# Interleaved batch-norm statistics of two rows, and one power of six columns a turn in an experts' loop

**Trace summary.** How to read it: one execution, slowest core, us unless ns; L and a number is a source line. 1 busy time by engine, 2 the same in 40 slices (tenths; PEclk the granted TensorE clock), 3 DMA queues, 4 the chain that set the end, 5 groups by cost and what they waited for, 6 DMA issues and landing times.

```text
span 462.9 us, 9478 instructions
## 1 busy us (share of the span) xinstructions
PE 400.7 (87%) x3339; PEld 279.4 (60%) x3339; DVE 271.9 (59%) x686; ACT 202.9 (44%) x413; POOL 128.4 (28%) x185
## 2 busy tenths in 40 slices
PE   5999999999999998879899999999978399767630
PEld 5799999999999996443344444444544144555420
DVE  0554434445443447479799999992795300688860
ACT  2323243333334331681287877777211100777640
POOL 7820000000000002362111111110620472368885
PEclk9899999999999999899999999999999599999855
DMA  6841110111111700079622223331000124500000
GB/s 160 326 36 31 30 31 0 29 29 29 29 29 32 239 3 1 11 181 315 235 55 67 58 61 72 71 72 25 1 1 0 46 104 138 152 7 30 30 24 5
DMA packets 36203, 32.35 MB, mean 70 GB/s; under 512 B 8450, under 2 KB 31586, under 8 KB 35661
## 3 DMA queue, kind: packets, MB, share of 16 engines
q1 hardware_dynamic: 34700, 28.77, 22.8%
q0 software_dynamic: 1472, 3.18, 1.9%
HBM read 18.49 MB, written 13.84 MB: 70 GB/s over the span
## 4 chain that ended last, share of the span: by engine, by line
PE 65%; POOL 12%; DVE 11%; issue 4%; DMA 3%; ACT 3%; POOLq 0%; SPq 0%; ACTq 0%; DVEq 0%
PE PS L839 8%; PE PS L910 5%; PE PS L690 5%; PE PS L709 5%; PE PS L714 5%; PE PS L676 5%; PE PS L727 4%; PE PS L733 4%; PE PS L823 4%; POOL sorted_rows L596 3%; POOL out L618 3%; PE PS L851 2%; POOL RSX L607 2%; PE PS L846 2%; POOL RS L613 2%
## 5 line engine op out<-in xcount | busy, mean ns | idle before, releaser
L1043 ACT ACTIVATE ARENA<-PS 128x512 f32<-128x512 f32 (+1 forms) x96 | 58.0, 604 | 122.8 <-PE PS L690 42.6
L1154 ACT ACTIVATE PT<-PS 128x512 f32<-128x512 f32 x128 | 69.8, 601 | 37.7 <-PE PS L910 37.4
L1368 DVE TENSOR_REDUCE NM<-PS 128x4 f32<-128x1024 f32 x66 | 78.1, 1211 | 3.7 <-PE PS L823 2.9
L851 PE MATMUL PS<-XT,IDN 128*128 128x512 f32 (+1 forms) x116 | 53.5, 600 | 7.4 <-issue 7.4
L525 POOL TENSOR_SCALAR VE<-MV 128x4 f32<-128x4 f32 x4 | 0.9, 230 | 156.5 <-DVE MV L1311 156.5
L839 PE MATMUL PS<-PT,VS 128*32 128x256 f32 x512 | 40.9, 391 | 0.0
L851 PEld LDWEIGHTS PS<-XT,IDN 128*128 128x128 f32 x116 | 21.5, 197 | 30.0 <-issue 29.5
L1269 DVE TENSOR_TENSOR ARENA<-PS,IDN 128x512 f32<-128x512 f32 x24 | 16.6, 691 | 38.2 <-PE PS L714 38.2
L910 PE MATMUL PS<-STK 51*128 51x256 bf16 x256 | 36.0, 272 | 1.5 <-ACT PT L1154 0.5
L1278 DVE COPY ARENA<-PS 128x512 f32<-128x512 f32 x22 | 15.2, 691 | 26.8 <-PE PS L733 26.8
L1264 DVE TENSOR_TENSOR ARENA<-PS,MASK 128x512 f32<-128x512 f32 x24 | 15.6, 686 | 23.6 <-PE PS L701 23.5
(11 more groups left out here) (209 smaller groups left out, 750.1 us busy)
## 6 DMA issues: line engine op xcount, KB each, us to landing
ARENA<-in_lw SPq DMA_DIRECT2D x12, 321.0 KB
STK<-key_rows SPq DMA_DIRECT2D x18, 192.0 KB, 3.4
STK<-query_rows SPq DMA_DIRECT2D x18, 192.0 KB, 3.8
sorted_rows<-VS SPq DMA_DIRECT2D x2, 1430.0 KB, 7.7
ARENA<-sorted_rows SPq DMA_DIRECT2D x11, 260.0 KB, 2.8
key_rows<-ARENA SPq DMA_DIRECT2D x6, 384.0 KB, 7.3
query_rows<-ARENA SPq DMA_DIRECT2D x6, 384.0 KB, 8.6
W<-in_w SPq DMA_DIRECT2D x2, 1024.0 KB, 6.1
```

The costliest lines, as they stand in the source:

```text
L851: mm(PS[:, 4, 0:width], IDN[:], XTF[:, 0:width], start=True, stop=True)
L1043: copy = lambda out, in_: nc.scalar.activation(out, in_, ACT.Copy)
L1154: nc.scalar.activation(PT[:, (2 * j + k) % 4], PS[:, 4 + k, :].rearrange("p (h t) -> p h t", h=2), ACT.Exp).then_inc(s_exp, 1)
L1368: nc.vector.tensor_reduce(NM[:, slot, j // 4, :, h:h + 2, j % 2], PS[:, 2 * (j % 2):2 * (j % 2) + 2, :].rearrange("p g (h t) -> p g h t", ...
```

**Timings so far.**

- median of 3 runs: 466.57 us (466.33 to 467.96)
- the profiled execution: 464.76 us, span 462.9 us
- busy, share of the span: TensorE 87%, VectorE 59%, ScalarE 44%, POOL 28%
- chain that ended last, by engine: TensorE 65%, POOL 12%, VectorE 11%, issue 4%, DMA 3%, ScalarE 3%
- experts' loop: from the first hidden statistics at 391.2 us to the end

**Reference program.**

```python
def _layernorm(x, eps=1e-05):
    m = jnp.mean(x, axis=-1, keepdims=True)
    v = jnp.var(x, axis=-1, keepdims=True)
    return (x - m) / jnp.sqrt(v + eps)

x = _layernorm(x + attention_layers(x))              # 128 columns
...
x = _ln(src + attn, n1_g, n1_b)                      # 128 columns
def expert(W1, B1, G, Bt, W2, B2, rsc):
    hh = xr @ W1 + B1                                # 256 columns
    hh = gelu(_ln(hh, G, Bt))
    return (hh @ W2 + B2) * rsc + xr
moe = outs[chosen expert] * jnp.sum(wts)
f = _ln(x + moe, n2_g, n2_b)                         # 128 columns
...
x = _layernorm(x + f)                                # 128 columns
```

**Modification.**

`bn_stats` gives six numbers: count, mean and sum of squared deviations of the elements at even places, and the same of those at odd places. The change hands it two rows interleaved (`"p k c -> p c k"`), so that one instruction gives mean and squared sum of both rows, and there is no `bn_aggr`; the variance is the squared sum times 1/C (or 1/F), taken in the instruction that adds eps. This is done in all norms. In the experts' loop the six columns of a turn (hidden of pair i+1, block of pair i-3, sum of pair i-1) share one power on POOL; the addition of eps for the sum is moved to VectorE; the second half of the sum (`block_sum`) and all behind it (last norm, output rows, scatter) come one turn later, so the loop has one turn more, and the output tile `FT` has 5 buffers in place of 4.

```diff
-NFT, NLD = 4, 2
+NFT, NLD = 5, 2
+MEA, SQ = 1, 2
...
+        def stage_columns(i):
+            return slice(0 if i + 1 < NPAIR else 2, 6 if 0 <= i - 1 < NPAIR else 4)
...
@@ POOL, norms ahead of the loop
-                nc.gpsimd.tensor_scalar(VE[:, t], MV[:, t, 1], EPS, None, ALU.add).then_inc(s_ve, 1)
+                nc.gpsimd.tensor_scalar(VE[:, t], MV[:, t, SQ], 1.0 / C, EPS, ALU.mult, ALU.add).then_inc(s_ve, 1)
...
@@ POOL, experts' loop
-            def hidden_and_block_rstd(i):
-                u = i % 2
+            def rstds(i):
+                u, k = i % 2, stage_columns(i)
+                if 0 <= i - 3:
+                    pool.wait_ge(s_mv4, i - 2)
+                    nc.gpsimd.tensor_scalar(VE6[:, u, 2:4], MV6[:, u, 2:4, SQ], 1.0 / C, EPS, ALU.mult, ALU.add).then_inc(s_vel, 1)
                 if i + 1 < NPAIR:
                     pool.wait_ge(s_mvx, i + 2)
-                if i >= 2:
-                    pool.wait_ge(s_mv4, i - 1)
-                k = slice(0 if i + 1 < NPAIR else 2, 4 if i >= 2 else 2)
-                nc.gpsimd.tensor_scalar(VEX[:, u, k], MVX[:, u, k, 1], EPS, None, ALU.add).then_inc(s_vex, 1)
-                pool.wait_ge(s_vex, i + 2)
-                nc.gpsimd.tensor_tensor(RSX[:, u, k], VEX[:, u, k], NH[:, k], ALU.pow).then_inc(s_rsx, 1)
-
-            def sum_rstd(m):
-                pool.wait_ge(s_mv3, m + 1)
-                nc.gpsimd.tensor_tensor(VE3[:, m % 2], MV3[:, m % 2, :, 1], XS[:, m, :, CEPS], ALU.add).then_inc(s_ve3, 1)
-                pool.wait_ge(s_ve3, m + 1)
-                nc.gpsimd.tensor_tensor(RS3[:, m % 2], VE3[:, m % 2], NH[:, 0:2], ALU.pow).then_inc(s_rs3, 1)
+                    nc.gpsimd.tensor_scalar(VE6[:, u, 0:2], MV6[:, u, 0:2, SQ], 1.0 / F, EPS, ALU.mult, ALU.add).then_inc(s_vex, 1)
+                    pool.wait_ge(s_vex, i + 2)
+                if 0 <= i - 3:
+                    pool.wait_ge(s_vel, i - 2)
+                if 0 <= i - 1 < NPAIR:
+                    pool.wait_ge(s_ve6, i)
+                nc.gpsimd.tensor_tensor(RS6[:, i % 2, k], VE6[:, i % 2, k], NH[:, k], ALU.pow).then_inc(s_rs6, 1)
...
-            for i in range(-1, NPAIR + 2):
-                hidden_and_block_rstd(i)
-                if 0 <= i - 1 < NPAIR:
-                    sum_rstd(i - 1)
-                if 0 <= i - 3 < NPAIR:
-                    scatter_rows(i - 3)
+            for i in range(-1, NPAIR + 3):
+                rstds(i)
+                if 0 <= i - 4 < NPAIR:
+                    scatter_rows(i - 4)
             scatter_rows(NPAIR - 1)
...
@@ ScalarE
-            for i in range(NPAIR + 2):
+            for i in range(NPAIR + 3):
...
-                if i >= 2:
-                    output_rows(i - 2)
+                if i >= 3:
+                    output_rows(i - 3)
...
@@ VectorE, norms ahead of the loop
-            def statistics(src, i, k0):
-                for k in range(4):
-                    o = nc.vector.bn_stats(ST[:, 4 * i + k, :], src(k))
-                o.then_inc(s_st, 1)
-                dve.wait_ge(s_st, k0 + i + 1)
-                for k in range(4):
-                    o = nc.vector.bn_aggr(MV[:, 4 * i + k, :], ST[:, 4 * i + k, :])
+            def two_rows(out, two):
+                return nc.vector.bn_stats(out.rearrange("p k s -> p (k s)"), two.rearrange("p k c -> p c k"))
+
+            def statistics(src, i):
+                for k in (0, 2):
+                    o = two_rows(MV[:, 4 * i + k:4 * i + k + 2, :], src[:, k:k + 2, :])
                 o.then_inc(s_mv, 1)
...
@@ VectorE, experts' loop (of the lines taken out, those of the order of the turn)
-            hidden_statistics(0)
-            shifts(-1)
-            for i in range(NPAIR + 2):
-                if i + 1 < NPAIR:
-                    hidden_statistics(i + 1)
+            def sum_centred(m):
                 for k in range(2):
                     f = FT[:, m % NFT, k, :]
-                    o = stt(f, f, MV3[:, m % 2, k, 0:1], ROWS[:, 2, :], ALU.subtract, ALU.mult)
+                    o = stt(f, f, MV6[:, (m + 1) % 2, 4 + k, MEA:MEA + 1], ROWS[:, 2, :], ALU.subtract, ALU.mult)
                 o.then_inc(s_f2, 1)
...
+            def block_sum(m):
                 dve.wait_ge(s_f2, 2 * m + 1)
                 for k in range(2):
                     f = FT[:, m % NFT, k, :]
-                    o = stt(f, f, RS3[:, m % 2, k:k + 1], XS[:, m, k, C:2 * C], ALU.mult, ALU.add)
+                    o = stt(f, f, RS6[:, (m + 1) % 2, 4 + k:5 + k], XS[:, m, k, C:2 * C], ALU.mult, ALU.add)
                 o.then_inc(s_f2, 1)
                 dve.wait_ge(s_f2, 2 * m + 2)
...
+            for i in range(-1, NPAIR + 3):
+                u, m = i % 2, i + 1
+                if m < NPAIR:
+                    dve.wait_ge(s_h1, m + 1)
+                    two_rows(MV6[:, u, 0:2, :], PS[:, m % 2, :].rearrange("p (k f) -> p k f", k=2)).then_inc(s_mvx, 1)
                 if 0 <= i - 1 < NPAIR:
                     weighted_sum(i - 1)
+                    two_rows(MV6[:, u, 4:6, :], FT[:, (i - 1) % NFT]).then_inc(s_mv3, 1)
+                    dve.wait_ge(s_mv3, i)
+                    stt(VE6[:, u, 4:6], MV6[:, u, 4:6, SQ], 1.0 / C, XS[:, i - 1, :, CEPS], ALU.mult, ALU.add).then_inc(s_ve6, 1)
+                if 0 <= i - 2 < NPAIR:
+                    block_sum(i - 2)
+                    two_rows(MV6[:, 1 - u, 2:4, :], FT[:, (i - 2) % NFT]).then_inc(s_mv4, 1)
+                if 0 <= i - 1 < NPAIR:
+                    sum_centred(i - 1)
                 shifts(i)
-                if 0 <= i - 1 < NPAIR:
-                    block_sum(i - 1)
```

More of the change, by code:

```diff
@@ L124, in build @@
         NH = sb("NH", [P, NT])
-        ST, MV, VE, RS = sb("ST", [P, NT, 6]), sb("MV", [P, NT, 2]), sb("VE", [P, NT]), sb("RS", [P, NT])
+        MV, VE, RS = sb("MV", [P, NT, 3]), sb("VE", [P, NT]), sb("RS", [P, NT])
         OT = QF
@@ L149, in build @@
         ONE3 = sb("ONE3", [P, P], bf16)
[L151 to L154, removed]
+        MV6 = sb("MV6", [P, 2, 6, 3])
+        VE6, RS6 = (sb(n, [P, 2, 6]) for n in ("VE6", "RS6"))
+        NBX = sb("NBX", [P, 2, 4])
         NB = sb("NB", [P, NT])
@@ L244, in build @@
         s_tok = sem("residual_transposed")
-        s_st = sem("statistics_taken")
         s_mv = sem("mean_variance_ready")
@@ L317, in build @@
         s_h1 = sem("hidden_done")
[L318 to L321, removed]
+        s_mvx, s_mv3, s_mv4 = (sem(f"{n}_statistics") for n in ("hidden", "sum", "block"))
+        s_vex, s_vel = sem("hidden_variance_plus_eps"), sem("block_variance_plus_eps")
+        s_ve6 = sem("variances_plus_eps")
+        s_rs6 = sem("rstds")
         s_nbx = sem("hidden_and_block_shift")
@@ L327, in build @@
         s_f1 = sem("weighted_sum_ready")
-        s_mv3 = sem("sum_mean_variance")
-        s_ve3 = sem("sum_variance_plus_eps")
-        s_rs3 = sem("sum_rstd")
         s_f2 = sem("block_sum_steps")
-        s_mv4 = sem("block_mean_variance")
         s_f4 = sem("output_rows_ready")
@@ L517, in _ @@
             pool.wait_ge(s_stk0, 4)
+            for a in (MV6, VE6):
+                nc.gpsimd.memset(a[:], 1.0).then_inc(s_stk0, 1)
             pool.wait_ge(s_zf, 64)
@@ L533, in _ @@
                     pool.wait_ge(s_rs, i + 1)
-                    nc.gpsimd.tensor_tensor(VE[:, t], MV[:, t, 0], RS[:, t], ALU.mult).then_inc(s_nb0, 1)
+                    nc.gpsimd.tensor_tensor(VE[:, t], MV[:, t, MEA], RS[:, t], ALU.mult).then_inc(s_nb0, 1)
                     pool.wait_ge(s_nb0, i // 2 + 1)
@@ L1188, in hidden_normalise @@
                     o = nc.scalar.activation(HN[:, u, k, :], PS[:, u, k * F:(k + 1) * F], ACT.Identity,
-                                             scale=RSX[:, i % 2, k:k + 1], bias=NBX[:, i % 2, k:k + 1])
+                                             scale=RS6[:, i % 2, k:k + 1], bias=NBX[:, i % 2, k:k + 1])
                 o.then_inc(s_nrm, 1)
@@ L1203, in output_rows @@
             def output_rows(m):
-                i = m + 2
+                i = m + 3
                 act.wait_ge(s_nbx, i + 2)
@@ L1207, in output_rows @@
                     f = FT[:, m % NFT, k, :]
-                    o = nc.scalar.activation(f, f, ACT.Identity, scale=RSX[:, i % 2, 2 + k:3 + k], bias=NBX[:, i % 2, 2 + k:3 + k])
+                    o = nc.scalar.activation(f, f, ACT.Identity, scale=RS6[:, i % 2, 2 + k:3 + k], bias=NBX[:, i % 2, 2 + k:3 + k])
                 o.then_inc(s_f4, 1)
@@ L1315, in _ @@
                 dve.wait_ge(s_tok, i + 1)
-                statistics(lambda k: PS[:, 4 + i, k * P:(k + 1) * P], i, 0)
+                statistics(PS[:, 4 + i, :].rearrange("p (k c) -> p k c", k=4), i)
                 if i == 0:
@@ L1323, in _ @@
                         n = 4 * j + k
-                        o = nc.vector.tensor_scalar(XN[:, n, :], PS[:, 4 + j, k * P:(k + 1) * P], MV[:, n, 0:1], RS[:, n:n + 1],
+                        o = nc.vector.tensor_scalar(XN[:, n, :], PS[:, 4 + j, k * P:(k + 1) * P], MV[:, n, MEA:MEA + 1], RS[:, n:n + 1],
```

(26 more changed lines are left out.)

**Predicted.** POOL was taken to bound the experts' loop from 409 us on. Gains of 2.5 us (loop), 1.0 (first norm) and 0.4 (second norm) summed to 3.9 us, from 466.6 to 462.7 us, likely between 460.8 and 465.4.

**Outcome.** Faster: a run takes 1.2% less time than it did.

| | before | after |
|---|---|---|
| median | 466.62 us (466.33 to 467.96) | 460.97 us (460.47 to 462.31) |
| ratio | | 0.9878, 95% interval 0.9850 to 0.9906 |
| the profiled execution | 464.76 us, span 462.9 us | 460.47 us, span 458.7 us |
| VectorE busy, instructions | 271.9 us, 686 | 259.6 us, 551 |
| POOL busy, instructions | 128.4 us, 185 | 122.4 us, 174 |

The changed kernel is 5.65 us faster (1.2%). The two profiled executions differ by 4.2 us in span. Some executions of the experiments showed a lower granted clock and took up to 479 us; all ratios, and the gains worked out from them, are of the others.

The account below looks back on a forecast made before the run.

Parts of the forecast that it names:

- the loop's term: Experts' loop: net gain of 2.5 us, with POOL shedding about 3.8 us of work over all turns.
- the terms of the norms: Norms ahead of the loop: 1 us gained in the first, 0.4 us in the second, where filler matmuls hide most.
- POOL's turn: Experts' loop from 409 us on: POOL bounds it; its turn falls from 5.04 to 4.65 us, 0.4 less.
- The six-column power: POOL in the experts' loop: about 1.36 us, from 1.04 for four columns and 0.72 for two.
- VectorE's turn: Experts' loop: VectorE drops its aggregations and stays below POOL's turn, at about 4.0 us.
- the work that POOL sheds: Experts' loop: over all turns POOL sheds about 3.8 us of work.
- both costs: Experts' loop: power waiting for the weighted sum, about 1 us at the start; one turn more, about 1 us at the end.
- The rival: Interleaved reads at half rate: VectorE's turn grows to 5.3 us, overtaking POOL; norms lose; about 470 us; slower by over 0.5%: 0.10.

**Why the prediction held, and what its sum had wrong.**

The forecast was 462.7 us; the kernel takes 460.97, faster as foretold and near the low end of the range. The gain was 5.65 us where 3.9 were forecast. That the time fell inside the range is in part luck, as the loop's term rested on the wrong cause and the terms of the norms were too small.

**The main cause of the outcome is the interleaving of two rows in one `bn_stats`, without `bn_aggr`.** With it in all norms and the loop's staging left as before, the kernel was 4.6 us faster (ratio 0.9901, 0.9878 to 0.9923) where the whole change, on the same chip, brought 5.6 (0.9879, 0.9855 to 0.9902). (The kernels with the interleaving and the old staging in the loop leave out the right scaling of two variances; the number, shapes and order of their instructions are those of a kernel that scales them rightly.) The one power of six columns with the later second half of the sum, alone in the loop with `bn_aggr` kept, brought nothing (1.0023, 0.9992 to 1.0055).

**POOL's turn.** The prediction said that POOL bounds a full turn of the experts' loop, and that the turn falls from 5.04 to 4.65 us. This held: it fell to 4.50. The six-column power took 1.35 us as estimated from the two- and four-column ones (0.72 and 1.04); each addition took 0.19 us instead of 0.25, and a scatter's first instruction 1.06 instead of 1.18. VectorE's turn, put at about 4.0 us, was below POOL's as forecast: in a turn of 4.50 us it waited 1.05 us for the power and worked the other 3.45.

**The loop's net gain.** It was put at 2.5 us. With the loop alone changed the kernel was 2.75 us faster (ratio 0.9941, 0.9909 to 0.9974), and from the first hidden statistics to the last scatter the trace went from 67.3 to 64.6 us. The number held, but the step that gave it failed in its attribution. It credited the gain to the work that POOL sheds, 3.8 us, and let the interleaving only keep VectorE "below that". Its own terms, 3.8 less 1 at the start and 1 at the end, give 1.8 us and not 2.5. Taken apart: the interleaving alone in the loop, with two powers a turn, already brought the last scatter to 64.7 us and the kernel 2.4 us (ratio 0.9948, 0.9919 to 0.9978); the new staging alone, with `bn_aggr`, brought it to 67.9 us and the kernel nothing (ratio 1.0023, 0.9992 to 1.0055). What the prediction missed are the turns ahead of the first scatter. There POOL and VectorE wait for each other in a ring, and two of the three pairs of statistics of a turn lie on it: in the turn from 404 to 409 us VectorE waited 0.5 us for POOL's powers, and POOL 2.5 us for VectorE. That turn took 4.83 us; with the interleaving alone it took 4.10. The power of turn 4 came 2.2 us earlier, counted from the first hidden statistics: 0.8 us of it in the first two hidden statistics and their powers, 0.7 in turn 1 and 0.7 in turn 2. In the full turns, which POOL bounds, the interleaving alone changed little (5.04 to 4.99 us).

**Where the staging's gain went.** Beside the kernel with interleaving alone in the loop, the changed one gains 0.5 us in each full turn, 2.4 us from the power of turn 4 to that of turn 9 (22.6 against 25.0 us). It pays back 0.7 us ahead of turn 4, since the one power waits for the weighted sum, and 1.6 us after turn 9 (20.8 against 19.2 us), where one pair of row tiles more is still to be scattered and each pair costs POOL 2.5 us. Net 0.1 us by the traces, which is less than two traces of the same code differ by (0.5 us). By the times of the runs the new staging on top of the interleaving brings more, 0.3 to 1.0 us by the ratios and 0.4 to 1.5 by the medians; that part is not explained. The prediction had both costs, at about 1 us each; the first was 0.7 and the second 1.6.

**The norms ahead of the loop.** They were put at 1.4 us: 1.0 for the first and 0.4 for the second. Alone they brought 1.9 us (ratio 0.9959, 0.9937 to 0.9982). Over the four profiled executions with the old norms the first hidden statistics start at 390.6 to 393.5 us, over the four with the new ones at 389.1 to 390.1, on the mean 2.2 us earlier. Both terms were too small. In the second norm the time from its first statistics to the first row scatter fell from 37.0 to 36.2 us, 0.8 us and twice the forecast, and it did so in every profiled execution: 0.5 us up to the first power, as `bn_stats` and `bn_aggr` of four tiles went from 1.3 to 0.8 us, and 0.3 behind it. In the first norm VectorE's last normalisation starts 7.2 us behind its first statistics before and 5.8 us in all four executions with the new norms, 1.4 us less where 1.0 was forecast (timeline of VectorE, before and changed):

```profile
187.06 1.36 DVE L1324 TENSOR_SCALAR X<-PS,MV,RS 128x128 f32<-128x128 f32 x4 [0.28 <-POOL RS L527]
...
185.23 1.36 DVE L1319 TENSOR_SCALAR X<-PS,MV,RS 128x128 f32<-128x128 f32 x4 [0.81 <-POOL RS L527]
```

How much of it reaches the next stage varied. From the first statistics to the values' matmuls it took 23.67 us before, and 23.41 in the first profiled execution of the changed kernel but 21.73 in a later one: a gain of 0.3 or of 1.9. In between stands TensorE's clock. TensorE's busy time by stretch (stretch, its length, busy time with count, granted clock, DMA share, GB/s), first of the kernel before:

```profile
185.00:190.00 5.00, 4.31 (x13) 0.66 0.00 0
198.00:202.00 4.00, 1.34 (x4) 1.00 0.70 201
202.00:206.00 4.00, 4.00 (x27) 1.00 0.43 125
```

The changed kernel in the first profiled execution:

```profile
185.00:190.00 5.00, 3.51 (x15) 1.00 0.00 0
198.00:202.00 4.00, 3.55 (x5) 0.59 0.59 174
202.00:206.00 4.00, 4.00 (x32) 0.99 0.74 170
```

The changed kernel in the later one:

```profile
185.00:190.00 5.00, 3.94 (x14) 1.00 0.00 0
198.00:202.00 4.00, 2.71 (x7) 1.00 0.72 207
202.00:206.00 4.00, 4.00 (x35) 1.00 0.57 133
```

Before, part of the stretch from 185 us ran at the lower level (1.2 GHz), and two matmuls there took 2.08 us; in the first execution of the changed kernel they took 1.12. There the clock fell later instead, behind an idle time of 2.66 us that all three have: two matmuls at 198.4 us took 1.86 us where they take 1.12 at full clock, and the lead was nearly gone. The prediction had no term for this. That the earlier work of VectorE moved the fall was not shown: with the loop alone changed and these norms as before, the clock was full from 185 to 190 us too, and 0.72 from 202 to 206.

**The rival.** The prediction's way to the other side was that interleaved reads run at half rate, with about 470 us. They do not: two interleaved rows of 128 took 0.43 us, two of 256 took 0.69, less than the two separate `bn_stats` (0.49 and 0.73) even without their aggregations.

**The rest.** Loop alone (2.75 us) and norms alone (1.9) make 4.65 us by the ratios, and 3.3 and 2.2, so 5.5 us, by the medians; the remaining 1.0 or 0.1 of 5.65 lies within the intervals, and 0.4 us of the difference of the two first traces stands ahead of any changed instruction.

**What to carry to other kernels.**

Where a norm needs mean and variance of two rows, one `bn_stats` over both, interleaved, gives them without `bn_aggr` and without the wait between the two; it is worth most where statistics lie on a ring between two engines. An engine that is full in the steady turns bounds those turns only: in a loop of 11 pairs look also at the turns before it fills and at the drain, for by the traces a saving of 0.5 us in each of five turns was paid back by a stage more. Of a change that joins two ideas, time each alone: here one alone gave 4.6 of 5.6 us and the other alone nothing. And profile the same code more than once before a trace's difference of half a microsecond is given a cause.

**What the runs showed of the hardware that was not expected.**

- TensorE's granted clock between 185 and 206 us fell at different places: 0.66 in 185 to 190 us in three of four kernels with the old norms ahead of the loop, and in 198 to 206 us in the fourth; with the new ones 0.59 and 0.65 in 198 to 202 us in two executions, and not at all in these stretches in two others. Between the two executions of the changed kernel it moved 1.7 us of the first norm's gain. The Trainium skill, "TensorE: Matmul & The Clock Gate", Part 1, says of a kernel's start that the same kernel shows different numbers of slow matmuls from one execution to the next; the two executions of the changed kernel differ in the same way, at 198 us.
- POOL's tensor_scalar on a few columns took mostly 0.19 us with multiply and add on columns three apart, and 0.22 to 0.27 us with the add alone on columns two apart. With the new staging alone, also multiply and add on columns three apart, the first of two took 0.35 us in the full turns. The cause was not looked for.
- The first scatter instruction of a full turn took 1.18 us before, 1.13 with interleaving in the loop and 1.06 both with the new staging alone and in the changed kernel, with the same rows to scatter. What sets it stays open.
